# Adding gated expert outputs in DRAM onto the attention result by scatter, in a one-core transformer block

## The edit

The slot rows grow from 132 to 260 floats: behind the token index they carry the two weights of the token and its gate row. ScalarE multiplies gate and weight for each slot (`gate_rows`) and VectorE multiplies the biased output by that. The attention result of each batch is stored to `sum_dram` beforehand, and the scatter of each expert adds its rows there; each expert's scatters wait until those of the expert before have landed. Empty slots go to dump rows behind the tokens. The weighting at the end is gone, and four copies go from `sum_dram` to the output. The filling of DRAM at the start no longer covers `back_dram`, and the `weight` step moves ahead of `send`.

```diff
 SLOTS = TOPK * CAP
 SB = SLOTS // P
 FC = FF // P
-ROW = D + 4
+GATE = D + 4
+ROW = GATE + D
 NOWHERE = 1.0e6
...
             put(g, OTR_SLOTS[q], ("otr", b, q))
-        at = (24, 27, 32, 40, 64, 67, 72, 74, 75) if b < B - 2 else (15, 18, 23, 29, 43, 48, 53, 55, 56)
-        for n, stage in zip(at, ("ontr", "oproj", "ln2", "norm2", "h2tr", "logit", "gap", "rank", "send")):
+        at = (24, 27, 32, 40, 64, 67, 72, 74, 75, 75) if b < B - 2 else (15, 18, 23, 29, 43, 48, 53, 55, 56, 56)
+        for n, stage in zip(at, ("ontr", "oproj", "ln2", "norm2", "h2tr", "logit", "gap", "rank", "weight", "send")):
             put(g, n, (stage, b, 0, NT))
-        put(g, at[-1] + 2, ("weight", b))
+        put(g, at[3] + 1, ("keep", b))
+        put(g, at[3] - 1, ("gate", b))
     items = start
...
         hid = [carve(at + i * FC * SLOTS, FC * SLOTS, ("p (f s) -> p f s", {"f": FC})) for i in range(2)]
         at += 2 * FC * SLOTS
-        y_sb = [carve(at + i * SLOTS, SLOTS, ("p (b d) -> p b d", {"d": D})) for i in range(2)]
+        y_sb = [o_t[:, :, :].rearrange("p g s -> p (g s)")[:, i * SLOTS:(i + 1) * SLOTS].rearrange("p (b d) -> p b d", d=D)
+                for i in range(2)]
         dst = sb("dst", [P, E, SB], U32)
-        back = [carve(i * TOPK * S, TOPK * S, ("p (k n d) -> p k n d", {"k": TOPK, "d": D})) for i in range(B)]
...
                                 sp.dma_start(stack_k[i][row:row + MPIECES, :, :].rearrange("r h (n s) -> r (h n) s", s=P),
                                              ones_b[0:MPIECES, :].unsqueeze(1).broadcast_to([MPIECES, SLOTS_H * NT, P])
                                              ).then_inc(ones_ld, 16)
+                elif it[0] == "keep":
+                    b = it[1]
+                    sp.wait_ge(x2_done, NT * (b + 1))
+                    sp.dma_start(sum_dram[b * S:(b + 1) * S, :].rearrange("(n p) d -> p n d", p=P),
+                                 x_sb[:, b * NT:(b + 1) * NT, :]).then_inc(sum_st, 16)
                 elif it == ("load",):
...
                     sp.wait_ge(xt_full, e + 1)
                     sp.wait_ge(dst_done, e + 1)
+                    sp.wait_ge(gated_done, e + 1)
                     load_slots(e + 2)
                     sp.wait_ge(w1_done, e + 1)
...
             for i in range(2):
                 sp.wait_ge(returned[i], 16 * SB * E // 2)
             for b in range(B):
-                for k in range(TOPK):
-                    sp.dma_start(back[b][:, k], back_dram[k * T + b * S:k * T + (b + 1) * S, :]
-                                 .rearrange("(n p) d -> p n d", p=P)).then_inc(back_ld[b][k], 16)
-            for b in range(B):
-                if b % 2:
-                    sp.wait_ge(mix_d, b // 2 + 1)
-                else:
-                    sp.wait_ge(mix_p, b // 2 + 1)
-                sp.dma_start(out[b].rearrange("(n p) d -> p n d", p=P), x_sb[:, b * NT:(b + 1) * NT, :]
-                             ).then_inc(out_st, 16)
+                sp.dma_start(out[b].rearrange("(p n) d -> p (n d)", p=P),
+                             sum_dram[b * S:(b + 1) * S, :].rearrange("(p n) d -> p (n d)", p=P)).then_inc(out_st, 16)
             sp.wait_ge(out_st, 16 * B)
...
                     pool.wait_ge(slot_done, NT * b + hi)
                     pool.wait_ge(h2_done, NT * b + hi)
+                    pool.wait_ge(weight_done, NT * b + hi)
+                    pool.wait_ge(gate_done, b + 1)
                     pool.wait_ge(zeroed, FILLS)
                     for i in range(lo, hi):
                         for k in range(TOPK):
@@ -614,21 +617,16 @@
                                 slot_dram[:, :], bass.IndirectOffsetOnAxis(ap=slot[:, b, i, k:k + 1], axis=0),
                                 h2[b % 2][:, i, :], None, bounds_check=E * SLOTS - 1, oob_is_err=False,
                             ).then_inc(sent[b % 2], 16)
+            pool.wait_ge(sum_st, 16 * B)
             for e in range(E):
+                if e:
+                    pool.wait_ge(returned[(e - 1) % 2], 16 * SB * ((e - 1) // 2 + 1))
                 for n in range(SB):
                     pool.wait_ge(y_done, 2 * e + (n in OUT_TILES[1]) + 1)
                     pool.indirect_dma_start(
-                        back_dram[:, :], bass.IndirectOffsetOnAxis(ap=dst[:, e, n:n + 1], axis=0),
-                        y_sb[e % 2][:, n, :], None, bounds_check=TOPK * T - 1, oob_is_err=False,
+                        sum_dram[:, :], bass.IndirectOffsetOnAxis(ap=dst[:, e, n:n + 1], axis=0),
+                        y_sb[e % 2][:, n, :], None, bounds_check=T + SLOTS - 1, oob_is_err=True, compute_op=ALU.add,
                     ).then_inc(returned[e % 2], 16)
-            for b in range(0, B, 2):
-                pool.wait_ge(mix_1, b + 1)
-                link(pool.tensor_tensor(mix[:, b], mix[:, b], bc[:, b, 3, :].unsqueeze(1).broadcast_to([P, NT, D]),
-                                        ALU.mult))
-                pool.tensor_tensor(x_sb[:, b * NT:(b + 1) * NT, :], x_sb[:, b * NT:(b + 1) * NT, :], mix[:, b], ALU.add
-                                   ).then_inc(mix_p, 1)
...
                 for i, tiles in enumerate(OUT_TILES):
                     if e:
-                        pe.wait_ge(y_done, 2 * (e - 1) + i + 1)
+                        pe.wait_ge(bias_done, 2 * (e - 1) + i + 1)
                     for n in tiles:
                         for f in range(FC):
...
                     nc.scalar.copy(h2_t[:, cols], full(it)[:, cols]).then_inc(freed(it), 1)
+                elif kind == "gate":
+                    b = it[1]
+                    act.wait_ge(bc_done, b + 1)
+                    if b >= 2:
+                        act.wait_ge(sent[b % 2], 16 * NT * TOPK * (b // 2))
+                    nc.scalar.copy(h2[b % 2][:, :, GATE:ROW], bc[:, b, 3, :].unsqueeze(1).broadcast_to([P, NT, D])
+                                   ).then_inc(gate_done, 1)
...
+            def gate_rows(e):
+                act.wait_ge(xs_ld[e % 2], 16 * (e // 2 + 1))
+                if e >= 2:
+                    act.wait_ge(y_done, 2 * (e - 1))
+                half, edge = CAP // P, CAP % P
+                for n in range(SB):
+                    for k, rows in ((0, slice(0, P if n < half else edge)), (1, slice(0 if n > half else edge, P))):
+                        if (n <= half, n >= half)[k]:
+                            last = nc.scalar.activation(gated[e % 2][rows, n, :], xs[e % 2][rows, n, GATE:ROW], ACT.Copy,
+                                                        scale=xs[e % 2][rows, n, D + 1 + k:D + 2 + k])
+                last.then_inc(gated_done, 1)
             act.wait_ge(freed(("b1tr",)), reads(("b1tr",)))
...
                     nc.scalar.activation(hid[e % 2][:, f, :].rearrange("p (a s) -> p a s", a=2), ps_hid[n % 2], ACT.Gelu,
                                          bias=b1_t[:, n:n + 1]).then_inc(hid_done, 1)
-            for b in range(B):
-                act.wait_ge(back_ld[b][0], 16)
-                for i in range(NT):
-                    last = nc.scalar.activation(mix[:, b, i, :], back[b][:, 0, i, :], ACT.Copy,
-                                                scale=wtop[:, b, i, 0:1])
-                last.then_inc(mix_0, 1)
+                gate_rows(e)
...
-                    b = it[1]
-                    dve.wait_ge(gape_done, NT * (b + 1))
-                    dve.wait_ge(slot_done, NT * (b + 1))
-                    w0, w1 = wtop[:, b, :, 0], wtop[:, b, :, 1]
-                    link(nc.vector.tensor_scalar(wsum[:, :], gap_e[:, b, :], 1.0, None, ALU.add))
-                    link(nc.vector.reciprocal(w0, wsum[:, :]))
-                    link(nc.vector.tensor_tensor(w1, w0, gap_e[:, b, :], ALU.mult))
-                    link(nc.vector.tensor_scalar(rk[:, b], rk[:, b], float(CAP), None, ALU.is_le))
-                    link(nc.vector.tensor_tensor(wtop[:, b], wtop[:, b], rk[:, b], ALU.mult))
+                    b, lo, hi = it[1:]
+                    n = hi - lo
+                    dve.wait_ge(gape_done, NT * b + hi)
+                    dve.wait_ge(h2_done, NT * b + hi)
+                    w0, w1 = (h2[b % 2][:, lo:hi, D + 1 + k] for k in range(TOPK))
+                    link(nc.vector.tensor_scalar(wsum[:, lo:hi], gap_e[:, b, lo:hi], 1.0, None, ALU.add))
+                    link(nc.vector.reciprocal(w0, wsum[:, lo:hi]))
+                    nc.vector.tensor_tensor(w1, w0, gap_e[:, b, lo:hi], ALU.mult).then_inc(weight_done, n)
             def gather(e):
...
                 dve.wait_ge(xs_ld[e % 2], 16 * (e // 2 + 1))
-                nc.vector.tensor_tensor(dst[:, e, :], xs[e % 2][:, :, D], kadd[:, :], ALU.add).then_inc(dst_done, 1)
+                nc.vector.tensor_tensor(dst[:, e, :], xs[e % 2][:, :, D], dump[:, :], ALU.min).then_inc(dst_done, 1)
             def split_w1(e):
...
                                             b2_bc[:, e * D:(e + 1) * D].unsqueeze(1).broadcast_to([P, len(tiles), D]),
```

(56 more changed lines are left out.)

## The program it belongs to

```python
h = _layernorm(x) * (1 + ca) + sa
x = x + ga * attention(h)                      # 16 heads of 8
h = _layernorm(x) * (1 + cb) + sb
# experts, T = 2048 tokens, E = 8, top 2
probs_full = softmax(xt @ Wr)
topv, topi = top_k(probs_full, 2); topv = topv / sum(topv)
onehot = one_hot(topi, E)
keep = (cumsum(onehot, axis=0) <= capacity) * onehot
w = einsum('tk,tke->te', topv, keep)
h = gelu(einsum('td,edf->etf', xt, W1) + b1)
y = einsum('etf,efd->etd', h, W2) + b2
out = x + gb * einsum('te,etd->td', w, y)
```

## The kernel as it stood

| what | value |
|---|---|
| time, median of 3 | 401.01 us (398.83 to 402.81) |
| profiled execution, its own time | 401.24 us |
| its span in the trace | 399.5 us |
| busy PE / DVE / ACT / POOL | 272.8 / 234.0 / 144.1 / 156.9 us |
| granted TensorE clock, mean | 0.809 |
| HBM read / written | 18.06 / 16.92 MB |
| chain that ended last | PE 45%, DVE 22%, DMA 9%, issue 8%, ACT 7%, POOL 6% |

### Profiler output for the unedited kernel

The page is one execution under the profiler, slowest core; times in us unless marked ns, Lnnn a source line. Parts: engine busy times, 40 slices in busy tenths (PEclk is TensorE's granted clock), DMA queues, the critical chain, the costliest instruction groups (busy, mean ns, idle before and its releaser), DMA issues.

```text
span 399.5 us, 6737 instructions
## 1 busy us (share of the span) xinstructions
PE 272.8 (68%) x2526; PEld 168.6 (42%) x2526; DVE 234.0 (59%) x576; ACT 144.1 (36%) x209; POOL 156.9 (39%) x191
## 2 busy tenths in 40 slices
PE   3342747497886895769889798965128999999200
PEld 2111323153323442434444253434118999999200
DVE  4579896167646286578686869327635444540045
ACT  2110124164553452534556355641006433333050
POOL 5351446001730033736040435176700465567622
PEclk9957766686969596958999899885559999999855
DMA  5079039920189000169200210010123333312182
GB/s 171 0 212 162 15 93 266 272 49 2 42 238 160 3 1 2 46 155 192 91 0 3 75 36 3 2 54 2 46 78 120 106 121 119 113 51 72 34 236 80
DMA packets 38336, 35.19 MB, mean 88 GB/s; under 512 B 4251, under 2 KB 34564, under 8 KB 38304
## 3 DMA queue, kind: packets, MB, share of 16 engines
q1 hardware_dynamic: 33280, 24.78, 25.5%
q0 software_dynamic: 3584, 9.07, 7.5%
q10 hardware_dynamic: 1440, 0.92, 0.8%
HBM read 18.06 MB, written 16.92 MB: 88 GB/s over the span
## 4 chain that ended last, share of the span: by engine, by line
PE 45%; DVE 22%; DMA 9%; issue 8%; ACT 7%; POOL 6%; ACTq 2%; SPq 0%; POOLq 0%; DVEq 0%
PE ps L766 9%; PE ps L853 8%; PE ps L659 7%; DMA stack_q<-neg_t 7%; PE ps L839 6%; DVE mx L1086 6%; PE ps L667 3%; PE ps L710 3%; ACT probs L922 2%; ACT probs L964 2%; DVE probs L1243 2%; DVE xhat L1001 1%; POOL rstd L547 1%; ACT o_t L928 1%; PE ps L787 1%
## 5 line engine op out<-in xcount | busy, mean ns | idle before, releaser
L922 ACT ACTIVATE probs<-ps 128x1024 f32<-128x1024 f32 x80 | 81.4, 1028 | 86.3 <-PE ps L667 73.7
L1086 DVE TENSOR_REDUCE mx<-ps 128x2 f32<-128x768 f32 (+1 forms) x96 | 79.4, 863 | 24.7 <-PE ps L667 24.4
L621 POOL DMA_INDIRECT back_dram<-probs,dst x40 | 42.1, 1052 | 45.3 <-DVE probs L1221 35.6
L667 PE MATMUL ps<-halves 64*128 64x128 bf16 (+2 forms) x640 | 54.9, 254 | 0.0
L766 PE MATMUL ps<-probs,v_sb 128*32 128x256 f32 (+3 forms) x512 | 54.4, 507 | 0.8 <-ACT probs L922 0.8
L659 PE MATMUL ps<-stack_q,stack_k 50*128 50x512 bf16 (+3 forms) x256 | 35.6, 341 | 23.3 <-DMA stack_q<-neg_t 12.4
L613 POOL DMA_INDIRECT slot_dram<-h,slot x32 | 32.2, 1005 | 37.4 <-DVE slot L1177 28.8
L667 PEld LDWEIGHTS ps<-halves 64*128 64x128 bf16 x640 | 32.8, 108 | 17.6 <-issue 7.2
L964 ACT ACTIVATE probs<-ps,b_t 128x640 f32<-128x640 f32 x32 | 25.4, 796 | 39.8 <-PE ps L839 38.9
L659 PE MATMUL ps<-stack_k,stack_q 48*128 48x512 bf16 (+3 forms) x256 | 36.1, 347 | 4.3 <-ACT probs L922 3.4
L853 PE MATMUL ps<-rope_s,probs 128*128 128x128 f32 x320 | 37.1, 275 | 0.2 <-ACT probs L964 0.2
(11 more groups left out here) (158 smaller groups left out, 428.8 us busy)
## 6 DMA issues: line engine op xcount, KB each, us to landing
piece_k<-piece SPq DMA_DIRECT2D x24, 128.0 KB, 2.5
slot_dram<-empty POOLq DMA_DIRECT2D x4, 660.0 KB, 8.5
probs<-slot_dram SPq DMA_DIRECT2D x8, 330.0 KB, 3.6
piece_q<-piece SPq DMA_DIRECT2D x18, 128.0 KB, 2.4
stack_q<-piece_q SPq DMA_DIRECT2D x6, 384.0 KB, 6.9
stack_k<-piece_k SPq DMA_DIRECT2D x6, 384.0 KB, 10.8
back_dram<-empty POOLq DMA_DIRECT2D x4, 512.0 KB, 9.7
rope_c<-in_L_ffn_W SPq DMA_DIRECT2D x8, 256.0 KB, 4.0
```

Of the source, the lines that this page charges most:

```text
L621: pool.indirect_dma_start(back_dram[:, :], bass.IndirectOffsetOnAxis(ap=dst[:, e, n:n + 1], axis=0), y_sb[e % 2][:, n, :], None, bounds_ch ...
L667: last = nc.tensor.matmul(diagonals, select[r, :], mask[r, 0:n, at:at + hi - lo], start=False, stop=select is bottom, skip_group_check=True)
L922: nc.scalar.activation(probs[:, g % 2, u, :, :], pair(it), ACT.Exp, scale=SCALE).then_inc(exp_done, 1)
L1086: last = nc.vector.tensor_reduce(mx[g % 2][:, :, j, tiles - 1], to[:, :, col:col + tiles * P], AX.X, ALU.max)
```

## Timing with the edit

New time over old: 1.066, so slower.

| | before | after |
|---|---|---|
| time, median | 400.9 us (398.83 to 402.81) | 427.44 us (426.72 to 427.91) |
| ratio, with 95% interval | | 1.066 (1.061 to 1.072) |
| span of the profiled execution | 399.5 us | 425.0 us |

The account below looks back on a forecast made before the run. TensorE set the pace before; the change was to put slot loads, waiting for gate reads, on the path. 401 + 27 (loads) + 5 (scatters, multiply) - 13 (end) = 420 us, range 408 to 431.

Parts of the forecast that it names:

- The loads come onto the path: Expert stage: slot load waits for gate reads after the GELUs, making each expert 12.3 us instead of 8.86.
- The start costs 2.2 us: Start: sending with the weights and the larger first load cost about 2.2 us, first GELUs ending at 308.8, not 306.6.
- the 27 us for the loads: Expert stage: expert 7's transposes start at 377.2 instead of 349.9, so 27 us are lost.
- Five us lost in the last 15 scatters: End: each expert's scatters wait for the previous landing, 24.6 us for three experts; with the multiply about 5 us lost.
- Thirteen us won at the end: End: 20.4 us of loads, weighting, adding and stores shrink to four DRAM copies of 7.5 us, 13 us won.
- The way to the other side: Expert stage: if gate reads and load fit the slack before the next transposes, 395 us; faster by over 1% 0.08.

## Review

### Why the prediction was right in direction and missed two sizes

**The cause, stated outright.** The change makes the load of an expert's slot rows wait until ScalarE has read the gates out of the same buffer, and in ScalarE's order those reads come after the four GELUs. TensorE then waits for each of these loads, 19.9 us in all between 310 and 375 us, and the eighth expert's transposes start 24.7 us later than before (374.58 against 349.88). With the gate reads put ahead of the GELUs (and a third buffer for their products), that start falls back to 351.88. Next to this lies a second limit: the adding scatters, with each expert waiting for the landing of the one before. With the gate reads moved alone the kernel took 418.7 us, with plain scatters alone (they overwrite, and the sum is left out) 417.8, with both 392.7, against 427.4 with neither and 400.65 before.

**The loads come onto the path: held, and near in size.** The forecast made a loop of GELU end 5.4, gate reads 1.9, load 4.8 and hand-overs 0.2, which is 12.3 us instead of 8.86. Where the clock stayed at its full level, the expert took 11.74 us, with gate reads of 2.1 and 4.2 us from issue to transposes; the load was put 0.6 us too high. In the other four windows it took 12.8 to 13.2 us, 1.1 to 1.4 us more, since the granted clock there is 0.87 or 0.88 and matmuls that take 0.31 us at full clock show 0.47: TensorE had been idle for 2.5 us or more and ran part of the window at 1.2 GHz instead of 2.4. The Trainium skill, "TensorE: Matmul & The Clock Gate", Part 1, says that the clock is halved after idling and comes back under load. The trace agrees, with 0.87 or 0.88 after a wait in four windows and 1.00 in the five windows of before without one (305.60 to 349.88 us), but in one window the same wait of 2.5 us was followed by 1.00. The loop had no term for the clock; that error outweighs the load's, and the average is 12.78 us, 0.5 us above the forecast, 2.4 us over five experts.

**The start costs 2.2 us: not seen.** The forecast put that much on sending with the weights and on the first load. The first transposes came 2.1 us earlier than before. In four further traces with the same attention code they came at 293.96 to 294.72 us, against 292.81 in this trace and 294.94 before, so most of the 2.1 us is the spread of single executions. In the changed kernel the third expert's transposes started at 310.70 us and not at the 315.7 forecast, 5.0 us early, and with the 2.4 us lost over the five experts behind it the 27 us for the loads became 24.7. That this number came so near is in part luck, since the two errors have opposite signs.

**Five us lost in the last 15 scatters: the step that failed.** The forecast counted 5.1 us of issue and 3.1 us to hand over for each of the last three experts, "3 x (5.1 + 3.1) = 24.6", and took the issue distance of plain scatters, 1.28 us, for adding ones too. It measured 1.85, and 3.96 from the last issue of an expert to the first of the next. So 4 x 1.85 + 3.96 = 11.4 us for an expert instead of 8.2. The 15 scatters took 33.5 us instead of 20.5, and 2.0 us more were lost ahead of them, in a stretch with a granted clock of 0.84 instead of 1.00 that also holds the product with gate and weight: 14.9 us instead of 5. Of the 8.9 us by which the 24.6 was short, the issue distance makes 6.8 and the longer hand-over 2.0. With the add taken out alone, the instruction fell from 1.55 to 0.97 us and the software queue's packets from 8,736 to 4,256, which puts the distance on the add.

**Thirteen us won at the end: held.** Four copies from DRAM to DRAM took 6.3 us instead of the 7.5 forecast, in place of 20.4 us for loading, weighting, adding and storing: 14.1 us won.

**The way to the other side.** The forecast held that, with the loads off the path, about 395 us would remain. With only that done the kernel took 418.7 us, since the scatters then set the end. It took the plain scatters as well to reach 392.7. With the gate reads ahead and adding scatters kept, but even and odd experts adding into two arrays (whose sum is left out), it took 398.5 us, so waiting for the landing between experts cost 20 of the 418.7. The forecast had looked at the scatters for the last three experts alone, and not at what eight of them in a chain would cost once TensorE is faster than 11.4 us for an expert.

In sum 24.7 + 14.9 - 14.1 = 25.5 us between the spans, where 27 + 5 - 13 = 19 had been forecast.

### What to carry to other kernels

A second reader of a double-buffered input moves the time at which the next load may start; look where that reader stands in its engine's order, and put it as early as the data allows, here 2 us of reads ahead of 4 GELUs. Cost an adding scatter by a row of an adding scatter, and where groups of scatters must land one after the other, multiply the whole chain (issues plus landing) by the number of groups and compare it with the pace of the engine that feeds it. When two chains are close in length, undo both together before you judge either.

### What the runs showed of the hardware

- Adding in DRAM costs issue time on GpSimd: 1.55 us for a scatter of 128 rows of 512 bytes, against 0.97 without the add, and 8,736 instead of 4,256 packets in the software queue, 112 more for each of 40 scatters.
- With the gate reads ahead of the GELUs, the pause between experts was 3.94 us without slot loads and 6.47 us where a load of 650 KB was issued 0.4 us after the last scatter, whose landing took 5.7 us instead of the median 3.3. That the load is the reason was not isolated by a run.
- A 650 KB slot load landed after 4.1 us (median of eight; 4.1 to 4.3 in the variants), where the 330 KB one took 3.6: twice the bytes cost 0.5 to 0.7 us, less than the 1.2 us estimated.
- Four copies of 256 KB each from DRAM to DRAM, 1 MB in all, were done 6.3 us after the first issue.
